# A vision tower: token projection ahead of the spectral weight fold

**Trace summary.** The page is one execution under the profiler, slowest core; times in us unless marked ns, Lnnn a source line. Parts: engine busy times, 40 slices in busy tenths (PEclk is TensorE's granted clock), DMA queues, the critical chain, the costliest instruction groups (busy, mean ns, idle before and its releaser), DMA issues.

```text
span 379.5 us, 5979 instructions
## 1 busy us (share of the span) xinstructions
PE 333.6 (88%) x1929; PEld 269.9 (71%) x1930; DVE 141.8 (37%) x332; ACT 114.9 (30%) x309; POOL 58.9 (16%) x67
## 2 busy tenths in 40 slices
PE   5999899999999999999954499999999999999700
PEld 3766677666666777777833499989999999899600
DVE  0204967988747652434162012111311211131122
ACT  1013276977742331443240021122122212211100
POOL 0000215344440020410027000000000000000072
PEclk9999998999999999999865589999999999999955
DMA  7993000000189600000002118887438846850142
GB/s 256 386 422 128 0 0 3 1 2 2 35 360 405 242 2 0 0 2 0 0 19 102 37 43 307 328 329 272 138 152 282 306 187 248 304 223 28 41 105 87
DMA packets 17196, 54.85 MB, mean 145 GB/s; under 512 B 1900, under 2 KB 12762, under 8 KB 14874
## 3 DMA queue, kind: packets, MB, share of 16 engines
q1 hardware_dynamic: 16218, 52.20, 37.5%
q0 software_dynamic: 960, 2.43, 2.2%
HBM read 46.77 MB, written 7.85 MB: 144 GB/s over the span
## 4 chain that ended last, share of the span: by engine, by line
PE 74%; DMA 7%; DVE 6%; POOL 5%; issue 4%; ACT 1%; SPq 0%; POOLq 0%; ACTq 0%; DVEq 0%
PE bank L484 21%; PE bank L850 17%; PE bank L863 15%; PE bank L598 4%; DMA xs<-slot_rows 4%; PE bank L636 3%; DVE rstd L1040 3%; PE bank L622 2%; POOL spec L450 2%; PE bank L714 2%; POOL slot_rows L439 2%; PE bank L527 2%; PE bank L595 2%; PE bank L827 2%; DMA spec<-in_spec_c 1%
## 5 line engine op out<-in xcount | busy, mean ns | idle before, releaser
L850 PEld LDWEIGHTS bank<-late,wexp 128*128 128x128 f32 x608 | 73.4, 198 | 4.3 <-issue 3.5
L850 PE MATMUL bank<-late,wexp 128*128 x608 | 74.3, 282 | 2.0 <-issue 1.7
L863 PE MATMUL bank<-wexp,keym 128*128 128x256 f32 x304 | 68.7, 379 | 0.0
L1304 DVE TENSOR_SCALAR keym<-bank,wexp 128x128 f32<-128x128 f32 x76 | 21.4, 344 | 114.6 <-PE bank L850 114.6
L863 PEld LDWEIGHTS bank<-wexp,keym 128*128 128x128 f32 x304 | 56.3, 190 | 6.9
L1005 ACT ACTIVATE keym<-bank,wexp 128x128 f32<-128x128 f32 x76 | 21.7, 369 | 48.0 <-PE bank L850 48.0
L450 POOL DMA_INDIRECT spec<-slot_rows,slot x10 | 9.5, 945 | 155.2 <-POOLq L446 152.4
L1010 ACT ACTIVATE ysb<-bank 128x256 f32<-128x256 f32 x19 | 7.3, 384 | 85.9 <-PE bank L863 85.9
L414 POOL TENSOR_TENSOR patchm<-patchm,rden 111x444 f32<-111x444 f32 (+1 forms) x24 | 20.2, 843 | 23.7 <-DVE rden L1124 23.6
L598 PE MATMUL bank<-wexp,cen 128*111 128x444 f32 (+1 forms) x48 | 21.0, 518 | 0.0
L1040 DVE RECIPROCAL rstd<-std 128x296 f32<-128x296 f32 x8 | 16.0, 2000 | 8.2 <-ACT std L884 8.2
(11 more groups left out here) (164 smaller groups left out, 444.8 us busy)
## 6 DMA issues: line engine op xcount, KB each, us to landing
wexp<-in_experts SPq DMA_DIRECT2D x16, 2052.0 KB, 9.0
slot_rows<-ysb SPq DMA_DIRECT2D x1, 3456.0 KB, 27.5
xs<-slot_rows SPq DMA_DIRECT2D x21, 128.0 KB, 5.8
slot_rows<-ysb SPq DMA_DIRECT2D x19, 128.0 KB, 2.3
patchm<-in_patches SPq DMA_DIRECT2D x2, 888.0 KB, 9.4
late<-in_inproj_w SPq DMA_DIRECT2D x1, 1024.0 KB
late<-in_conv_w SPq DMA_DIRECT2D x1, 1024.0 KB
spec<-in_spec_c SPq DMA_DIRECT2D x3, 256.0 KB, 4.4
```

The lines of the kernel that those rows point to most:

```text
L850: mm = nc.tensor.matmul(up_bank[:, i * P:(i + 1) * P], w1[:, k, m * P:(m + 1) * P], xsT[:, bass.ds(j, 1), k, :].rearrange("p j n -> p (j n)"),
L863: mm = nc.tensor.matmul(y_bank[:, 0:D], hid[:, m, :], w2[:, m, :], start=m == 0, stop=m == HB - 1)
L1304: r = nc.vector.tensor_scalar(hid[:, 4 + i, :], up_bank_b[:, i * P:(i + 1) * P], b1[:, 4 + i:5 + i], 0.0, ALU.add, ALU.max)
```

**Old kernel.**

| What | Value |
|---|---|
| time, median of 3 runs | 384.51 us (382.22 to 388.6) |
| span of the profiled execution | 379.5 us |
| TensorE (PE) busy | 333.6 us, 88% |
| VectorE (DVE), ScalarE (ACT), GpSimd (POOL) busy | 141.8, 114.9 and 58.9 us |
| chain of waits, by engine | PE 74%, DMA 7%, DVE 6%, POOL 5%, issue 4% |
| DMA in the first three of 40 slices | 256, 386 and 422 GB/s |

**Computes.**

```python
h = tok(x)                                  # patches @ W_lin.T + b_lin, class token, positions: 16 images x 37 tokens, 256 wide
h = h + attn(_layernorm(h), Wq, Wk, Wv, Wo) # 16 heads of 16, rotary, causal
h = h + spectral_ffn(_layernorm(h))         # real(ifft(fft(x) @ w)) + bias
h = h + gated_conv(_layernorm(h))
h = h + experts(_layernorm(h))              # 16 experts, 2 selected for each token

def spectral_ffn(x):
    w = jax.lax.complex(w_freq_real, w_freq_imag)          # 256 x 256
    y = jnp.real(jnp.fft.ifft(jnp.einsum('bnd,do->bno', jnp.fft.fft(x, axis=-1), w), axis=-1))
    return y + bias
```

**Modification.** The loads of the token weights, of the patches and of the constants now stand ahead of those of the spectral weights and matrices. The four `spec_a` products stand between the products of the first layernorm, and the two `spec_m` products behind the query and key products of the first half. The jobs' list and VectorE's copies follow that order. GpSimd's program is as it was.

```diff
@@ -93,12 +93,11 @@
     def each(name, h, blocks):
         return [(name, h, m) for m in range(blocks)]
 
-    v = [("spec_a", part, j) for part in range(2) for j in range(DB)]
-    v += [("mean", 0, 0), ("mean", 0, 1)] + [("spec_m", d) for d in range(DB)]
+    v = [("mean", 0, 0), ("spec_a", 0, 0), ("mean", 0, 1), ("spec_a", 0, 1), ("spec_a", 1, 0), ("spec_a", 1, 1)]
     for h in range(2):
         v += [(x, h, m) for m in range(DB) for x in ("q", "k")]
         if h == 0:
-            v += [("fold", m) for m in range(DB)]
+            v += [("spec_m", d) for d in range(DB)] + [("fold", m) for m in range(DB)]
     v += [("score", u) for u in range(3)] + [("biases",)] + [("score", u) for u in range(3, len(UNITS))]
     v += each("wo", 0, DB) + [("mean", 1, 0)] + each("ffn", 0, DB)
     v += each("wo", 1, DB) + [("mean", 2, 0), ("mean", 1, 1)] + each("inh", 0, IB)
@@ -330,10 +329,6 @@
 
         @block.sync
         def _(sp):
-            for x in range(2):
-                sp.dma_start(specw[:, x, :, :], spec_w[:, x]).then_inc(spec_in[x], 16)
-                sp.dma_start(specc[:, x, :, :], spec_c[:, x]).then_inc(spec_in[x], 16)
-            sp.dma_start(specc[:, 2, :, :], spec_c[:, 2]).then_inc(spec_in[2], 16)
             sp.dma_start(tokw, tok_w).then_inc(tok_in, 16)
             sp.dma_start(tokadd[:, :], tok_add).then_inc(tok_in, 16)
             sp.dma_start(toksel[:, :], tok_sel).then_inc(tok_in, 16)
@@ -341,6 +336,10 @@
                 sp.dma_start(xpatch[:, :, h * HALF:(h + 1) * HALF], patches[:, :, h * HALF:(h + 1) * HALF]
                              ).then_inc(patches_in[h], 16)
             sp.dma_start(cst[:, :], consts).then_inc(const_in, 16)
+            for x in range(2):
+                sp.dma_start(specw[:, x, :, :], spec_w[:, x]).then_inc(spec_in[x], 16)
+                sp.dma_start(specc[:, x, :, :], spec_c[:, x]).then_inc(spec_in[x], 16)
+            sp.dma_start(specc[:, 2, :, :], spec_c[:, 2]).then_inc(spec_in[2], 16)
             sp.dma_start(attnw[:, :, :, :], attn_w).then_inc(attn_in, 16)
             sp.dma_start(wo, wo_w).then_inc(wo_in, 16)
             sp.dma_start(vec[:, :], vecs).then_inc(rest_in, 16)
@@ -517,16 +516,16 @@
 
             wr, wi = specw[:, 0], specw[:, 1]
             co, si, ns = specc[:, 0], specc[:, 1], specc[:, 2]
-            for part in range(2):
-                for j in range(DB):
-                    b = fill(("spec_a", part, j))
-                    js = slice(j * P, (j + 1) * P)
-                    for x, (w, f) in enumerate(((wr, co), (wi, si)) if part == 0 else ((wi, co), (wr, ns))):
-                        pe.wait_ge(spec_in[2 if part and x else x], 16 if part and x else 32)
-                        for k in range(DB):
-                            mm = nc.tensor.matmul(b[:, 0:D], w[:, k, js], f[:, k, :],
-                                                  start=x == 0 and k == 0, stop=x == 1 and k == DB - 1)
-                    mm.then_inc(v_full, 1)
+
+            def spec_a(part, j):
+                b = fill(("spec_a", part, j))
+                js = slice(j * P, (j + 1) * P)
+                for x, (w, f) in enumerate(((wr, co), (wi, si)) if part == 0 else ((wi, co), (wr, ns))):
+                    pe.wait_ge(spec_in[2 if part and x else x], 16 if part and x else 32)
+                    for k in range(DB):
+                        mm = nc.tensor.matmul(b[:, 0:D], w[:, k, js], f[:, k, :],
+                                              start=x == 0 and k == 0, stop=x == 1 and k == DB - 1)
+                mm.then_inc(v_full, 1)
 
             def spec_m(d):
                 b = fill(("spec_m", d))
@@ -554,13 +553,14 @@
             read_out("tok", 0, 1)
             mean(0, 0, hT, DB)
             tok(1, 1)
+            spec_a(0, 0)
             var(0, 0, DB)
             read_out("tok", 1, 1)
             mean(0, 1, hT, DB)
-            read_out("spec_a", 1, 1)
-            spec_m(0)
+            spec_a(0, 1)
+            spec_a(1, 0)
             var(0, 1, DB)
-            spec_m(1)
+            spec_a(1, 1)
 
 
             pe.wait_ge(attn_in, 16)
@@ -572,6 +572,9 @@
                         linear((name, h, m), fill((name, h, m))[:, 0:HALF],
                                [attnw[:, x, k, ms] for k in range(DB)], [xn[:, k, cols(h)] for k in range(DB)])
                 if h == 0:
+                    read_out("spec_a", 1, 1)
+                    for d in range(DB):
+                        spec_m(d)
 
                     pe.wait_ge(rest_in, 9 * 16)
                     for m in range(DB):
@@ -1045,10 +1048,11 @@
                                         ).then_inc(xn_ready, 1)
 
             nc.vector.memset(zeros, 0.0).then_inc(zeros_ready, 1)
-            for part in range(2):
-                for j in range(DB):
-                    b = take(("spec_a", part, j))
-                    nc.vector.tensor_copy(spa[:, part, j, :], b[:, 0:D]).then_inc(v_read, 1)
+            def spec_half(part, j):
+
+                b = take(("spec_a", part, j))
+                nc.vector.tensor_copy(spa[:, part, j, :], b[:, 0:D]).then_inc(v_read, 1)
+
             dve.wait_ge(const_in, 16)
             nc.vector.tensor_copy(identb[:, :], c("ident")).then_inc(bf16_consts, 1)
             nc.vector.tensor_copy(maskb[:, :, :], c("attmask", AW).unsqueeze(1).to_broadcast([AW, 4, AW])
@@ -1057,12 +1061,15 @@
                                  (slots16b, "slots16", EXPERTS)):
                 nc.vector.tensor_copy(dst[:, :], c(name, n)).then_inc(bf16_consts, 1)
             centre(0, 0, hT, DB)
+            spec_half(0, 0)
             centre(0, 1, hT, DB)
-            for d in range(DB):
-                b = take(("spec_m", d))
-                nc.vector.tensor_scalar(specm[:, d, :], b[:, 0:D], 1.0 / D, None, ALU.mult).then_inc(v_read, 1)
-                inverse(0, d)
-                normalise(0, d)
+            inverse(0, 0)
+            normalise(0, 0)
+            spec_half(0, 1)
+            spec_half(1, 0)
+            inverse(0, 1)
+            normalise(0, 1)
+            spec_half(1, 1)
 
 
             def by_image(x):
@@ -1091,7 +1098,11 @@
                         else:
                             dve.sem_inc(k_products, 1)
                 if h == 0:
+                    for d in range(DB):
+                        b = take(("spec_m", d))
+                        nc.vector.tensor_scalar(specm[:, d, :], b[:, 0:D], 1.0 / D, None, ALU.mult).then_inc(v_read, 1)
                     for m in range(DB):
+                        dve.wait_ge(v_read, VNUM["spec_m", DB - 1] + 1)
                         nc.vector.tensor_copy(folded[:, m, :], take(("fold", m))[:, 0:D]).then_inc(v_read, 1)
             for u in range(len(UNITS) + 1):
                 if u < len(UNITS):
```

**Estimate beforehand.** TensorE was taken to bound the first 50 us. Start and saved idle time gave plus 1.5 us, the new wait and rotations 5.3: 6.8 us, perhaps 0.5 more; predicted 391.5 us, range 387.5 to 395.5.

**Outcome.** Slower: a run takes 3.0% more time than it did.

The changed kernel takes 394.32 us, the median of six runs (390.17 to 396.62), against 383.88 us for the kernel before in the same comparison. The ratio is 1.0295, with a 95% interval of 1.0251 to 1.0339: slower by about 11 us. Ratios here compare fast executions alone (of these six, 396.62 us counts as slow), so they differ a little from the quotient of the medians. The profiled execution has a span of 392.5 us, 13.0 more than before.

The account below looks back on a forecast made before the run.

Parts of the forecast that it names:

- TensorE bounds the first 50 us, so a delay there goes through to the end: From first matmul at about 4.2 us to last value product at 50 us, TensorE idles only about 2.5 us.
- TensorE's start at 8.2 us: At the head, TensorE waits for 1,740 KB at 289 then 365 GB/s, starting 4 us later than the spectral products did.
- 2.5 us of idle time saved, 1 us lost around the rotations: Before the fold: minus 2.5 us of TensorE idle time, plus about 1 us around rotations ahead of the second key rotation.
- The token products begin as slowly as the spectral ones did before, so no matmul time is saved: At the head, the spectral products' slow beginning, some 2 us of their 10, was expected to recur in the token products.
- A gap of 4.3 us ahead of the fold of the output weights: After the last fold product, TensorE waits for clearing 2.0, first key addition 0.8 and two DVE rotation steps 1.4 us.
- 0.5 us if the clock falls in the gap: Perhaps 0.5 us more, on top of the 6.8 us sum, if TensorE's clock falls while it waits before the fold.

**Why the prediction was right, and which of its terms were too small.**

The main cause of the loss is the place of the two last fold products (`spec_m`) behind the query and key products, with GpSimd's program left as it was. GpSimd has to clear the value tile, which overlies the operands of these products, before it comes to the first key addition. The second key rotation waits for that addition, and TensorE's next job, the fold of the output weights, waits for the bank that this rotation reads. TensorE stands 4.55 us, and its clock falls. With the clearing moved behind the key additions the kernel took 387.42 instead of 394.32 us; with this one part of the change put into the kernel before, and nothing else, it took 393.33 us, where the kernel before takes 383.88.

The prediction was 391.5 us, within 387.5 to 395.5; measured were 394.32. It gave a change within 2% the larger chance, 0.54, and slower 0.43; it came out slower, by 2.95%. Point by point:

- **TensorE bounds the first 50 us, so a delay there goes through to the end.** Held. At the first score product the changed kernel is 10.6 us behind, and the measured loss is 2.95% of 383.88, 11.3 us.
- **TensorE's start at 8.2 us, when token weights and half the patches have landed, 4 us later than before.** Mis-sized: it started at 9.94 us, 5.8 later. The prediction counted 1,740 KB (1.78 MB) at the rate of the load queue as if they landed alone and in order. The rate was not what failed: by 8.2 us the queue had moved 242 GB/s on average, about 2.0 MB. In the first 10 us it moved 268 GB/s, about 2.7 MB, half as much again as TensorE was waiting for: loads issued behind were under way beside them. The part of the patches that counted took 7.78 us from issue to landing.
- **2.5 us of idle time saved, 1 us lost around the rotations.** Held within 0.3 us: TensorE, idle for 2.5 us in this part of the kernel before, is idle for 0.8 us between its first matmul and the end of the `spec_m` products.
- **The token products begin as slowly as the spectral ones did before, so no matmul time is saved.** Held: the first 12 took 5.90 us, the next 12 took 3.26. The slow start thus accounts for little of the loss, as the kernel before has one too (10 matmuls in the first 5 us, 25 in the next 5). The pace was that of an engine at rest, not of the loads beside it: on top of the moved clearing, 15 products of zeros were run in the time of waiting, and the first 12 token products took 3.23 instead of 5.60 us with as much DMA beside them (share 1.05). The fold of the output weights began 2.13 us earlier; the kernel took 384.64 us, and 387.42 without the zeros, with intervals that overlap. The Trainium skill, "TensorE: Matmul & The Clock Gate", Part 1, says that the throttled clock is the default and that activity releases it. These two pace figures agree; the granted clock that the profile shows does not tell them apart, as it reads 1.00 in both.
- **A gap of 4.3 us ahead of the fold of the output weights, for the clearing (2.0), the first key addition (0.8) and the rotation's two VectorE steps (1.4).** Held: 4.55 us. The three terms add up to 4.2, not 4.3.
- **0.5 us if the clock falls in the gap.** Mis-sized: the fold of the output weights ran at a granted clock of 0.68 and took 5.38 instead of 3.69 us, 1.7 us. No row stood behind the 0.5 us. With the `spec_m` products moved alone, behind a gap as long, the fold took 6.23 us, so the cost is not one fixed figure. With 9 products that nothing reads put into the gap, the clock stayed at 1.00 and the fold took 3.69 us. The same section of the Trainium skill ties the clock to how busy the engine has been of late, and this pair of runs agrees. The bias products of the last section, where the clock falls while the profile shows TensorE fully busy, do not agree by that measure.

So the direction, a later start at the head and the gap were foreseen with their mechanisms; the two terms that were too small, the landing by 1.8 us and the clock by 1.2, make 3.0 of the 3.3 us between the predicted sum (7.3 with the clock) and the 10.6 us at the first score product.

What is not settled: 0.4%, 1.6 us, is left when gap and slow start are both gone (ratio 1.0042). The output weights' fold then begins at 45.65 instead of 43.94 us, 1.7 us late, which fits in size. As the kernel before keeps its slow start, the later landing is better read from the run with the clearing moved alone, where the fold begins at 47.78 us, 3.8 us late: TensorE starts 5.7 us later there and is idle for 1.7 us less on the way, which makes 4.0. No run brought the landing forward, so this is worked out and not shown.

**What to carry to other kernels.**

When work moves behind other work, look for every engine that waits for it and read on in that engine's program: an in-order engine carries the wait to instructions that have nothing to do with it. Here a clearing of 2 us that nobody needed yet stood ahead of an addition that everybody needed, and moving two lines of GpSimd's program gave back 6.9 us. Starting with the longest load has a price as well: TensorE idled until 9.9 us instead of 4.2. It then began at a slow pace, as the kernel before did at its own start; work that filled the wait and ended with the landing removed that, even work whose result nothing reads.

**What the runs showed of the hardware that was not expected.**

The profile's granted clock does not show the slow start. In the kernel before it reads 1.00 from 4 to 14 us, though 10 matmuls ran in the first 5 us of that and 25 in the next 5; in the changed kernel it reads 1.00 from 9.9 to 16.0 us, where 12 token matmuls took 5.90 us. At the head, durations say more than that column.

A busy TensorE can lose its clock too. The products of the biases, 32 with one column of result, keep it busy without a break, and behind them the granted clock is 0.50, the lower level throughout. Windows of the changed kernel:

```profile
72.20:75.00 2.80, 2.80 (x20) 2.75 (x20) 1.00 (x2) 2.19 (x5) 0.88 (x1) 0.71 0.00 0
75.00:78.00 3.00, 3.00 (x9) 2.02 (x10) 1.92 (x7) 0.20 (x1) 0.93 (x1) 0.50 0.00 0
78.00:81.00 3.00, 3.00 (x16) 1.78 (x15) 2.34 (x6) 2.36 (x6) 0.93 (x1) 0.63 0.00 0
```

This stretch has two lengths. From the first score product to the output projection, where all these kernels do the same, the profiled executions took either 46.9 us (before; `spec_m` moved alone; clearing moved and 15 products of zeros; 9 products in the gap) or 48.4 to 48.5 us (changed; clearing moved; clearing moved and 22 products of zeros; 13 products in the gap). The granted clock accounts for the difference. Windows from 4 to 14 us behind the first score product, of the kernel before and of the changed one:

```profile
60.80:70.80 10.00, 10.00 (x64) 7.47 (x64) 7.57 (x19) 7.05 (x16) 4.11 (x5) 0.83 0.00 1
71.39:81.39 10.00, 10.00 (x50) 7.55 (x50) 6.43 (x16) 5.96 (x13) 3.25 (x4) 0.66 0.01 2
```

The mean clock in this window is 0.83 in all four short ones and 0.66 in all four long ones, and TensorE is busy throughout; 0.17 of 10 us is 1.7 us of full speed. So the clock stays at the lower level longer in the long ones. What decides between the two is not shown: it does not go with any one edit (15 or 22 products, 9 or 13 give one or the other). These 1.6 us are part of the 13.0 us between the two profiled spans, beside the 10.6 us at the first score product. They may be part of the 3.5 us, too, by which the kernel with 9 products in the gap came out faster than the changed one.
